# Node phases 0 to 3 of a four-layer graph network, written out group by group with more buffers

## The diff under test

The node phase after setup keeps its code under the name first_node_phase. The other four use a new node_phase in plain Python loops: no hardware loop, indices taken straight from end_row and start_row, four buffers for gathered rows, two for loads, h, table and (except for pre 3) psC. GpSimd first issues four groups of gathers, then alternates the scatter of g with the gather of g+4. The table copy for pre 1 and 3 goes from DVE to ACT; layer 1's bias b1 is added once to a row of the edge weights. In n3None, DVE divides group g+1 ahead of the norm of g, ACT does the scaling by 1/std in seven pieces, and the last bias is added to X one phase earlier, in n23. The DVE arithmetic of n12 is the same.

```diff
+            ch.link(v.tensor_tensor(k.we[64:65, :], k.we[64:65, :], k.b1[64:65, :], ALU.add))
...
-def node_phase(nc, k, a, post, pre):
+def first_node_phase(nc, k, a, post, pre):
...
+def node_phase(nc, k, a, post, pre):
+    NT, NG = k.NT, k.NG
...
+    AHEAD = 4
...
+        if GATHER:
+            rg = [ph.sb(f"rg{r}", [P, GT, W]) for r in range(AHEAD)]
...
+        if post == 0:
+            fsn = [ph.sb(f"fsn{q}", N3) for q in range(2)]
...
+        if post == 1:
+            part = [ph.sb(f"part{q}", [P, SUMS, GT, D]) for q in range(2)]
...
+        if post == 3:
+            y = [ph.sb(f"yg{q}", N3) for q in range(2)]
+            den = ph.sb("den", [P, GT, HEADS])
+            scaled = [ph.sb(f"scaled{q}", N3) for q in range(2)]
...
+        if pre is not None:
+            h = [ph.sb(f"h{q}", N3) for q in range(2)]
+            hT = ph.sb("hT", [P, GT * P])
+            tab = [ph.sb(f"tab{q}", [P, GT, TW]) for q in range(2)]
+            NPC = 1 if pre == 3 else 2
+            psC = [ph.ps(f"psC{q}", [P, 2048 if pre == 3 else 1024]) for q in range(NPC)]
...
+            def load(g):
+                q = g % 2
+                if post == 0:
+                    if g >= 2:
+                        sp.wait_ge(fsn_used, g - 1)
+                    sp.dma_start(fsn[q][:, :, :], nodes(k.tab0s)[:, group(g), 0:D]).then_inc(fsn_in[q], 16)
+                if post == 1:
+                    if g >= 2:
+                        sp.wait_ge(rows_used, g - 1)
+                    for t in range(SUMS):
+                        sp.dma_start(part[q][:, t, :, :], nodes(k.by_src[t][0:P * NT, :])[:, group(g), :]).then_inc(part_in[q], 16)
...
+            load(0)
+            load(1)
+            for g in range(NG):
+                if g + 2 < NG:
+                    load(g + 2)
+                store(g)
...
+        @block.gpsimd
+        def _(pool):
+            def gather(g):
+                if g >= AHEAD:
+                    pool.wait_ge(rows_used, g - AHEAD + 1)
+                for t in range(GT):
+                    n = g * GT + t
+                    pool.indirect_dma_start(rg[g % AHEAD][:, t, :], None, rows,
+                                            bass.IndirectOffsetOnAxis(ap=k.end_row[:, n:n + 1], axis=0)).then_inc(rows_in[g % AHEAD], 16)
+            def scatter(g):
+                to, at = (k.starts, 132) if pre == 3 else (k.spread, 0)
+                pool.wait_ge(tab_ready, g + 1)
+                for t in range(GT):
+                    n = g * GT + t
+                    pool.indirect_dma_start(to, bass.IndirectOffsetOnAxis(ap=k.start_row[:, n:n + 1], axis=0),
+                                            tab[g % 2][:, t, at:TW], None).then_inc(sent[g % 2], 16)
+            if GATHER:
+                for g in range(AHEAD):
+                    gather(g)
+            for g in range(NG):
+                if SPREAD:
+                    scatter(g)
+                if GATHER and g + AHEAD < NG:
+                    gather(g + AHEAD)
+            if SPREAD:
+                for q in range(2):
+                    pool.wait_ge(sent[q], NG // 2 * 16 * GT)
...
+            def norm(g):
+                xg, q = k.X[:, group(g), :], g % 2
+                center(xg)
+                if post == 2:
+                    v.wait_ge(cen_ready, g + 1)
+                    ch.step(v.tensor_tensor(xg, xg, bc_mid(k.lnb[:, :], GT), ALU.add))
+                deviation(g)
...
+            if post == 3:
+                def deviate(g):
+                    deviation(g)
+                    v.reciprocal(r7[:, :], v7[:, :]).then_inc(r_ready, 1)
+                def result(g):
+                    xg, s = k.X[:, group(g), :], scaled[g % 2]
+                    v.wait_ge(scale_done, g + 1)
+                    ch.link(v.tensor_tensor(s[:, :, :], s[:, :, :], bc_mid(k.lns[:, :], GT), ALU.mult))
+                    v.tensor_tensor(xg, s[:, :, :], xg, ALU.add).then_inc(x_done, 1)
+                gated(0)
+                for g in range(NG):
+                    if g + 1 < NG:
+                        gated(g + 1)
+                    v.wait_ge(gelu_done, g + 1)
+                    if g >= 1:
+                        v.wait_ge(scale_done, g)
+                    center(y[g % 2][:, :, :])
+                    if g >= 1:
+                        result(g - 1)
+                    deviate(g)
+                result(NG - 1)
+                return
...
+            if post == 0:
+                weigh(0)
+            for g in range(NG):
+                finish(g)
+                if post == 0 and g + 1 < NG:
+                    weigh(g + 1)
+                norm(g)
+                if pre == 2 and g >= 1:
+                    table(g - 1)
+            if pre == 2:
+                table(NG - 1)
...
+            def table(g):
+                q = g % 2
+                act.wait_ge(tab_ps, g + 1)
+                if g >= 2:
+                    act.wait_ge(tab_out[q], g // 2 * 16 * stores)
+                    act.wait_ge(sent[q], g // 2 * 16 * GT)
+                pc = psC[g % NPC][:, 0:GT * ST].rearrange("p (t c) -> p t c", c=ST)[:, :, 0:NC]
+                act.activation(tab[q][:, :, 0:NC], pc, ACT.Copy).then_inc(tab_ready, 1)
...
+            if post == 3:
+                def gelu(g):
+                    act.wait_ge(rows_used, g + 1)
+                    act.activation(y[g % 2][:, :, :], y[g % 2][:, :, :], ACT.Gelu).then_inc(gelu_done, 1)
+                gelu(0)
+                for g in range(NG):
+                    if g + 1 < NG:
+                        gelu(g + 1)
+                    square(g)
+                    act.wait_ge(r_ready, g + 1)
+                    for t in range(GT):
+                        last = act.activation(scaled[g % 2][:, t, :], cen[:, t, :], ACT.Copy, scale=r7[:, t:t + 1])
+                    last.then_inc(scale_done, 1)
+                return
+            if post == 0:
+                weights(0)
+            if post == 2:
+                mlp(0)
+            for g in range(NG):
+                if g + 1 < NG and post == 0:
+                    weights(g + 1)
+                if g + 1 < NG and post == 2:
+                    mlp(g + 1)
+                square(g)
+                transposed(g)
+                if pre != 2:
+                    table(g)
...
+            w = {1: k.w1, 2: k.pw, 3: k.w3}[pre]
+            if post == 2:
+                mlp(0)
+            for g in range(NG):
+                if post == 2 and g + 1 < NG:
+                    mlp(g + 1)
+                pe.wait_ge(h_ready, g + 1)
...
             setup_phase(nc, k, a)
-            node_phase(nc, k, a, None, 0)
+            first_node_phase(nc, k, a, None, 0)
             ends_phase(nc, k, a)
```

More of the change, by code:

```diff
@@ L859, in _, with nodes, group, store @@
                 group(NG - 1, True)
+def node_phase(nc, k, a, post, pre):
+    NT, NG = k.NT, k.NG
+    W = {0: 136, 1: 0, 2: 128, 3: 136}[post]
+    NC = {1: 128, 2: 128, 3: 136, None: 0}[pre]
+    ST = {1: 128, 2: 128, 3: 256, None: 0}[pre]
+    TW = {1: 132, 2: 128, 3: 136, None: 0}[pre]
+    rows = {0: k.rows0, 1: None, 2: k.rows2, 3: k.rows0}[post]
+    GATHER, SPREAD = post != 1, pre in (1, 3)
+    AHEAD = 4
+    stores = {1: 1, 2: 1, 3: 2, None: 1}[pre]
+    with Phase(nc, f"n{post}{pre}") as ph:
+        N3 = [P, GT, D]
+        s7, m7, v7, r7 = (ph.sb(x, [P, GT]) for x in ("s7", "m7", "v7", "r7"))
+        y, cen, sq = ph.sb("y", N3), ph.sb("cen", N3), ph.sb("sq", N3)
+        psA = ph.ps("psA", [P, 1024])
+        dve_step = ph.sem("dve_step")
+        x_done = ph.sem("x_done")
+        cen_ready, sq_ready, var_ready, std_ready = (ph.sem(x) for x in ("cen_ready", "sq_ready", "var_ready", "std_ready"))
+        rows_used = ph.sem("rows_used")
+        if GATHER:
+            rg = [ph.sb(f"rg{r}", [P, GT, W]) for r in range(AHEAD)]
+            rows_in = [ph.sem(f"rows_in{r}") for r in range(AHEAD)]
+        if post == 0:
+            fsn = [ph.sb(f"fsn{q}", N3) for q in range(2)]
+            ex = [ph.sb(f"ex{q}", [P, 2, GT * HEADS]) for q in range(2)]
+            mx, den = ph.sb("mx", [P, GT, HEADS]), ph.sb("den", [P, GT * HEADS])
+            fsn_in = [ph.sem(f"fsn_in{q}") for q in range(2)]
+            fsn_used, ex_arg, ex_done = ph.sem("fsn_used"), ph.sem("ex_arg"), ph.sem("ex_done")
+        if post == 1:
+            part = [ph.sb(f"part{q}", [P, SUMS, GT, D]) for q in range(2)]
+            y2 = ph.sb("y2", N3)
+            part_in = [ph.sem(f"part_in{q}") for q in range(2)]
+        if post == 2:
+            aT, uT = ph.sb("aT", [P, GT * P]), ph.sb("uT", [P, GT * P])
+            psB = ph.ps("psB", [P, 1024])
+            aT_ps, aT_ready, z_ps, u_ready, post_mm, post_used = (
+                ph.sem(x) for x in ("aT_ps", "aT_ready", "z_ps", "u_ready", "post_mm", "post_used"))
+        if post == 3:
+            y = [ph.sb(f"yg{q}", N3) for q in range(2)]
+            den = ph.sb("den", [P, GT, HEADS])
+            scaled = [ph.sb(f"scaled{q}", N3) for q in range(2)]
```

(205 more changed lines are left out.)

## The computation

```python
h = maximum(_layernorm(x), 0); x = x + gat(h, src, dst)            # layer 0: 4 heads, softmax over in-edges and self
h = maximum(_layernorm(x), 0); x = x + conv(h, src, dst, edge64)   # layer 1: relu(segment_sum(h[col] @ W + b + edge @ We + be, row))
h = maximum(_layernorm(x), 0); x = x + schnet(h, src, dst, dist)   # layer 2: h + mlp(segment_sum(...)); mlp = silu(. @ mw1 + mb1) @ mw2 + mb2
h = maximum(_layernorm(x), 0); x = x + gat2(h, src, dst, edge16)   # layer 3: layernorm(gelu(agg)) * ln_scale + ln_bias
```

## Baseline

| | before |
|---|---|
| median of 3 runs | 11045.51 us |
| profiled execution, its own time | 11035.24 us |
| its span | 11033.5 us |
| busy: PE, DVE | 5522.5 us (50%), 6130.6 us (56%) |
| busy: ACT, POOL | 2333.6 us (21%), 7790.1 us (71%) |
| packets on the software DMA queue | 401696, 474.45 MB |
| instructions | 101362 |

### Its profile

The page is one execution under the profiler, slowest core; times in us unless marked ns, Lnnn a source line. Parts: engine busy times, 40 slices in busy tenths (PEclk is TensorE's granted clock), DMA queues, the critical chain, the costliest instruction groups (busy, mean ns, idle before and its releaser), DMA issues. The chain is left out here.

```text
span 11033.5 us, 101362 instructions
## 1 busy us (share of the span) xinstructions
PE 5522.5 (50%) x25095; PEld 4439.9 (40%) x25095; DVE 6130.6 (56%) x14809; ACT 2333.6 (21%) x4091; POOL 7790.1 (71%) x7075
## 2 busy tenths in 40 slices
PE   3015665565266555555552267876886433333330
PEld 2015655565254444444442134443443333333330
DVE  7827777777565444444442645455554345555556
ACT  2001111111243333333331033333332200000002
POOL 0567777776668888888888167777774577777774
PEclk7557777777555555555555556555555655555555
DMA  7835555554355555555554533434432244444442
GB/s 256 302 116 192 188 189 191 187 192 147 87 114 87 95 87 86 86 86 87 94 87 45 185 114 120 126 120 128 126 121 72 49 111 118 117 118 115 113 117 67
DMA packets 599284, 1388.89 MB, mean 126 GB/s; under 512 B 172180, under 2 KB 427414, under 8 KB 548358
## 3 DMA queue, kind: packets, MB, share of 16 engines
q0 software_dynamic: 401696, 474.45, 24.0%
q1 hardware_dynamic: 189198, 805.66, 20.8%
q10 hardware_dynamic: 8064, 105.98, 2.4%
HBM read 750.29 MB, written 635.28 MB: 126 GB/s over the span
## 5 line engine op out<-in xcount | busy, mean ns | idle before, releaser
L1028 POOL DMA_INDIRECT e_row<-tab,e_sidx x3136 | 2987.8, 953 | 1233.4 <-issue 954.9
L1342 POOL DMA_INDIRECT by_src<-e_sums,e_to x1568 | 2502.7, 1596 | 531.5 <-issue 389.6
L1028 POOL DMA_INDIRECT e_row<-tab0s,e_sidx x1568 | 1508.2, 962 | 478.9 <-issue 477.5
L1127 DVE SCALAR_TENSOR_TENSOR e_row<-e_row,e_kb 128x132 f32<-128x132 f32 (+1 forms) x4536 | 1621.0, 357 | 162.3
L1473 PE MATMUL e_sps<-e_f,e_same 128*128 128x128 f32 x3136 | 766.4, 426 | 1142.7 <-issue 1096.8
L1189 PE MATMUL e_eT<-ident,e_row 128*128 128x128 f32 x3136 | 712.2, 313 | 1229.1 <-DMA e_row<-tab0s,e_sidx 1229.1
L1215 PE MATMUL e_scp<-wet,e_eft 16*128 16x4 f32 x3136 | 677.5, 349 | 1297.2 <-DMA e_eft<-in_edge_attr_T 1297.2
L1215 PEld LDWEIGHTS e_scp<-wet,e_eft 16*128 16x128 f32 x3136 | 672.8, 327 | 1302.1 <-issue 676.8
L1473 PEld LDWEIGHTS e_sps<-e_f,e_same 128*128 128x128 f32 x3136 | 703.4, 329 | 1184.5 <-issue 1123.6
L880 DVE SCALAR_TENSOR_TENSOR e_f<-e_f,e_kb 128x132 f32<-128x132 f32 x3024 | 1080.5, 357 | 108.7
L1189 PEld LDWEIGHTS e_eT<-ident,e_row 128*128 128x128 f32 x3136 | 551.2, 220 | 1233.1 <-issue 1233.1
(11 more groups left out here) (280 smaller groups left out, 7515.6 us busy)
## 6 DMA issues: line engine op xcount, KB each, us to landing
rows<-e_row SPq DMA_DIRECT2D x112, 1904.0 KB, 6.9
e_f<-spread SPq DMA_DIRECT2D x112, 1848.0 KB, 7.7
spread<-zero_rows ACTq DMA_DIRECT2D x56, 1848.0 KB
rows<-e_row SPq DMA_DIRECT2D x56, 1792.0 KB
e_attr<-in_edge_attr_T SPq DMA_DIRECT2D x56, 896.0 KB, 11.3
e_row<-tab,e_sidx POOLq DMA_INDIRECT x3136
by_src<-e_zero SPq DMA_DIRECT2D x98, 480.0 KB
n_part<-by_src SPq DMA_DIRECT2D x98, 448.0 KB, 5.9
```

The lines of the kernel that those rows point to most:

```text
L1028: pool.indirect_dma_start(R[q][:, j, 0:GC], None, table, bass.IndirectOffsetOnAxis(ap=sidx[q][:, j:j + 1], axis=0)).then_inc(rows_in[q], 16)
L1127: ch.link(v.scalar_tensor_tensor(out=rq[:, j, 0:SUM], in0=prev, scalar=kb[q][:, j:j + 1], in1=rq[:, j, 0:SUM], op0=ALU.mult, op1=ALU.add))
L1342: pool.indirect_dma_start(k.by_src[j % SUMS], bass.IndirectOffsetOnAxis(ap=to[q][:, j:j + 1], axis=0), sums[q][:, j, :], None, compute_op= ...
```

## On the chip

| | before | after |
|---|---|---|
| median | 11044.62 us (4 runs) | 10886.59 us (4 runs, 10881.8 to 10892.51) |
| profiled execution, its own time | 11035.24 us | 10882.72 us |
| its span | 11033.5 us | 10880.9 us |

What follows compares the result with a forecast made beforehand. GpSimd's issue of indirect transfers was taken to bound n01, n23 and n3None, DVE n12. Savings of 55 + 80 + 63 + 2 = 200 us gave 10848 us, range 10815 to 10915.

Steps and rivals of the forecast that it cites:

- GpSimd's issue bounds n01, n23 and n3None: Node phases: GpSimd's issue of indirect transfers, 196 each in n01 and n23, 98 in n3None, sets the time after the change.
- the 392 transfers of n01 and n23 keep their 1.27 us from one to the next, 249 us a phase: n01 and n23: 396.1 us busy plus 102.1 us of "issue" gaps both stay, 1.27 us a transfer, 249 us a phase.
- n01 55 us less: Phase n01: 249 us of issue and about 22 us for the window's ends make 271 instead of 326 us.
- the ends of the window: n01: first landing, last landing and barriers, estimated at about 22 us on top of 249 us of issue.
- n23 80 us less, the TensorE and ACT chain close to GpSimd's pace: Phase n23: 271 instead of 362 us would be 91 less; four TensorE-ACT exchanges a group, nearly GpSimd's pace, leave 80.
- n3None 63 us less, tail 20 us: Phase n3None: 98 transfers in about 125 us with four buffers, last group's tail about 20; 150 instead of 213 us.
- n12 2 us less: Phase n12: DVE is busy 200 of 260 us; the second load buffer removes no DVE work, so 2 us less.
- index copies and the waits behind them are part of what goes: n01 and n23 on GpSimd: index copies and waits behind them, 23.7, 10.7 and 5.3 us, are removed.
- The way to the other side: Instruction fetch stretches GpSimd's 490 gaps from 0.3 to 0.8 us, DVE's some 800 steps by up to 0.3; 11080 us; slower: 0.03.

## Looking back

### Why the direction and most of the size were right, and where 42 us were lost

**Main cause.** GpSimd issues 490 indirect transfers in three of the four phases, and after the change nothing else binds there between its first transfer and its last. Before, it stood still for 182.1 us beyond the 0.30 us that always lie between two transfers; after, for 6.2 us. Most of it is due to the four buffers for gathered rows: with one of them instead of four in the changed kernel (and three groups of gathers ahead instead of four), it took 10992.77 us instead of 10886.59, so they are worth 106 of the 158 us. With GpSimd's copies of the indices put back too it took 11016.43 us, 24 us more. The written-out form is the third part: giving only GpSimd of the kernel before constants instead of a loop brought 22 us (11016.12 us); that it is the remaining 23 us of the changed kernel rests on the size alone. The other new things (more buffers for loads and tables, the new order on DVE, ACT's share) brought nothing in sum while there was one row buffer: the changed kernel with one buffer and copies took 11016.43 us, the kernel before with only GpSimd written out 11016.12 us.

**Claim: GpSimd's issue bounds n01, n23 and n3None.** Right. When DVE's second inputs in n01 and n3None came from PSUM, GpSimd's transfers grew shorter (213.4 to 187.5 us in n01, 108.2 to 92.5 in n3None) and the kernel, which then computed other values, took 10841.89 us, 45 us less. When 28 table copies of 1.1 us went back to DVE, the time stayed (10880.56 us), though GpSimd's wait for the table in n23 grew from 4.5 to 16.9 us.

**Claim: the 392 transfers of n01 and n23 keep their 1.27 us from one to the next, 249 us a phase.** This term was mis-sized, and it is the main miss. n01 took 272.9 us from its first transfer to its last, n23 268.7, and n3None's 98 took 137.8 us instead of 125. A transfer cost 1.39, 1.37 and 1.41 us. Two things were missed:
- The gap is 0.30 us at every transfer, before and after. The profile before puts it down to "issue" only where nothing else ended it, so its 102.1 us of "issue" over 392 transfers gave 0.26 us. That is 0.04 x 490 = 20 us over the three phases.
- The transfers themselves grew longer, 1.02 to 1.08 us on average (501.9 to 527.0 us in all), where they were expected to stay. 83 of 490 transfers are over 1.15 us, 50 before; each ends 0.81 to 0.86 us after the end of a DVE operation of 128x896 with two SBUF inputs, and the longest takes 1.87 us instead of 0.95. The four gathers ahead, with which GpSimd runs beside DVE without a pause, explain only a part: with one row buffer there were still 70. The Trainium skill states in "SBUF — State Buffer", section "Who interferes with whom", that a DVE instruction with two SBUF inputs contends with a GpSimd instruction that reads SBUF. The transfers' indices lie in SBUF, so by that rule second inputs in PSUM should free GpSimd; the run with them there agrees, with no transfer over 0.96 us left in n3None and none over 0.99 us in n01.

**Claim: n01 55 us less.** It gave 31.6 us, the whole miss being the transfers' cost (272.9 instead of 249 us): the ends of the window were estimated at 22 us and are 294.0 - 272.9 = 21.1 us.

**Claim: n23 80 us less, the TensorE and ACT chain close to GpSimd's pace.** It gave 67.2. The chain does not bind: GpSimd waits for the table 4.5 us in all. The 11 us set aside for it hid part of the transfers' mis-size.

**Claim: n3None 63 us less, tail 20 us.** 207.4 us from first transfer to the end became 163.6, so 43.8 less. Of the 19 us that are missing, 13 are the transfers (137.8 instead of 125 us) and 6 the tail, which took 25.8 us instead of 20 (17.7 before). The timeline after of the tail:

```profile
10854.19 0.95 POOL L979 DMA_INDIRECT n3None_rg<-rows,end_row  x1 [0.30 <-issue]
...
10857.38 1.09 DVE L1027 TENSOR_TENSOR n3None_yg<-n3None_rg,n3None_den 128x896 f32<-128x896 f32 x1
10858.38 1.08 DVE L1066 TENSOR_REDUCE n3None_s<-n3None_yg 128x7 f32<-128x896 f32 x1
...
10864.64 2.15 ACT L1188 ACTIVATE n3None_scaled<-n3None_cen,n3None_r 128x128 f32<-128x128 f32 x7 [0.27 <-DVE n3None_r L1106]
10866.89 1.09 DVE L1066 TENSOR_REDUCE n3None_s<-n3None_yg 128x7 f32<-128x896 f32 x1 [2.29 <-ACT n3None_scaled L1188]
...
10876.45 1.09 DVE L1112 TENSOR_TENSOR X<-n3None_scaled,X 128x896 f32<-128x896 f32 x1
```

Since DVE divides group g+1 ahead of the norm of g, the norm of the group before the last (10858.38) waits for the last rows too. Two norms, 8.5 us apart, follow the last transfer instead of one. So the tail came to be 8 us longer than before.

**Claim: n12 2 us less.** It gave 5.4 us: DVE's work is the same, but its group takes 15.85 us instead of 16.26. The trace before has small waits of DVE for itself in each group, two of 0.15 and 0.16 us and one of 0.26 us, and the one after has none. When only GpSimd was written out, n12 stayed as before (211.8 us from the first sum of parts to the last, 211.4 before, 206.0 after), so the gain goes with the other engines' part of the change; which part of it was not tested.

**Claim: index copies and the waits behind them are part of what goes.** Half right. The profile before shows 23.7, 10.7 and 5.3 us of waits behind them, but copies put back into the changed kernel, in written-out form, cost nothing clear of the noise with four row buffers (10891.43 us) and about 24 us with one. Two thirds of the wait behind a copy belonged to the looped form, 0.81 to 0.89 us against 0.27 to 0.28.

**Sum.** Against the 200 us forecast the phases gave 148: 23 us are missing in n01, 13 in n23, 19 in n3None, and n12 gave 3 more. The medians lie 158 us apart, 10 us more than the phases account for. Nothing in the prediction stands for these 10 us, so that the miss was 42 us and not 52 is luck.

**The way to the other side**, written-out code stretching the gap between transfers to 0.8 us, did not come: the gap stayed at 0.30 us. The price put on it was low by its own terms: 490 x 0.5 us are 245 us, which on top of the 200 us less make 11090 us, not 11080, before anything is added for DVE.

### What to carry to other kernels

Where one engine issues all transfers, count its issues, and price each by the distance from one start to the next, as the timeline shows it, never by busy time plus the idle time that one releaser is given. Then remove what makes it wait; row buffers gave 106 us, getting rid of the looped form on GpSimd 22. Once it never waits, what it shares with a neighbour is the next cost: here DVE's second inputs read from PSUM instead of SBUF were worth 45 us more, in a kernel that computed other values. What it costs to bring the true operands into PSUM was not measured.

### What the runs showed of the hardware

- An indirect transfer of 128 rows takes GpSimd 0.94 to 0.99 us where no DVE operation of 128x896 reads two inputs from SBUF, and a gap of 0.30 us lies behind it, in loops and in written-out code alike.
- Beside DVE operations with two SBUF inputs it takes up to 1.87 us, and the long ones end 0.81 to 0.86 us after such an operation. Most of these DVE operations keep their 1.09 us; one, the sum of two products in n01, takes 1.15 us after the change and 1.09 us before it.
- Between GpSimd's copy and the transfer that waits for it 0.81 to 0.89 us pass when the wait is on a register's value with an increment behind it, 0.27 to 0.28 us when it is on a constant with no such increment (the first copy of a phase apart).
